# Four partial sums in DRAM instead of two for the expert outputs of a mixture-of-experts layer

### What does this kernel compute?

```python
x = x + xattn(layernorm(x), ctx)            # 16 heads, latent keys and values of width 64
h = layernorm(x)
w, idx = top_k(softmax(h @ router_w.T + bias), 4)   # 16 experts
w = w / sum(w)
out_e = (silu(h @ gate[e]) * (h @ up[e])) @ down[e] # 256 -> 224 -> 256
x = x + sum over the 4 chosen experts of w * out_e
```

### What was edited?

Four sums `acc0` to `acc3` replace `even` and `odd`; tile j goes to sum j mod 4. An add waits for the add four tiles earlier. Sum 0 starts as the attention's output, the other three as zeros. At the end SyncE reads sums 1 and 3, ScalarE's queue sums 0 and 2, and VectorE makes three passes of four chunks each: 0 and 1, then 3, then 2. `SUMC` and `SUMD` lie in SBUF that earlier stages no longer use; `KR` and `KVT` become two halves of one tensor for this.

```diff
+NA = 4
         def nth_add(q, j):
-            return 16 * (UN // 2 * q + j // 2 + 1)
+            return 16 * (UN // NA * q + j // NA + 1)
@@ SyncE
-            sp.dma_start(odd[0:B * S, :].rearrange("(t p) i -> p t i", p=P), ZERO[:, :].unsqueeze(1).to_broadcast([P, T, D])).then_inc(zeroed, 16)
+            for a in range(1, NA):
+                sp.dma_start(acc[a][0:B * S, :].rearrange("(t p) i -> p t i", p=P),
+                             ZERO[:, :].unsqueeze(1).to_broadcast([P, T, D])).then_inc(zeroed, 16)
...
             for c in range(CH):
-                sp.dma_start(SUMB[:, c, :], chunk(odd, c)).then_inc(part_in[1][c], 16)
+                sp.dma_start(SUMB[:, c, :], chunk(acc[1], c)).then_inc(part_in[1][c], 16)
+            sp.wait_ge(added[3], sp.to_reg(adds(used, 3)))
+            for c in range(CH):
+                sp.dma_start(SUMD[:, c, :], chunk(acc[3], c)).then_inc(part_in[3][c], 16)
             for c in range(0, CH, 2):
-                sp.wait_ge(summed, c + 1)
+                sp.wait_ge(summed[2], c + 1)
                 sp.dma_start(chunk(out, c), SUMA[:, c, :]).then_inc(merged, 16)
@@ GpSimd
-                met((scaled, g + 1), (idx_ready, g + 1), (added[j % 2], nth_add(q, j - 2)))
-                gp.indirect_dma_start(out=even if j % 2 == 0 else odd,
+                met((scaled, g + 1), (idx_ready, g + 1), (added[j % NA], nth_add(q, j - NA)))
+                gp.indirect_dma_start(out=acc[j % NA],
@@ ScalarE
             act.wait_ge(added[0], act.to_reg(adds(used, 0)))
             for c in range(CH):
-                act.dma_start(SUMA[:, c, :], chunk(even, c)).then_inc(part_in[0][c], 16)
+                act.dma_start(SUMA[:, c, :], chunk(acc[0], c)).then_inc(part_in[0][c], 16)
+            act.wait_ge(added[2], act.to_reg(adds(used, 2)))
+            for c in range(CH):
+                act.dma_start(SUMC[:, c, :], chunk(acc[2], c)).then_inc(part_in[2][c], 16)
@@ VectorE
             for c in range(CH):
-                for a in range(2):
-                    dve.wait_ge(part_in[a][c], 16)
-                dve.tensor_tensor(SUMA[:, c, :], SUMA[:, c, :], SUMB[:, c, :], ALU.add).then_inc(summed, 1)
+                dve.wait_ge(part_in[0][c], 16)
+                dve.wait_ge(part_in[1][c], 16)
+                dve.tensor_tensor(SUMA[:, c, :], SUMA[:, c, :], SUMB[:, c, :], ALU.add).then_inc(summed[0], 1)
+            for c in range(CH):
+                dve.wait_ge(part_in[3][c], 16)
+                dve.wait_ge(summed[0], c + 1)
+                dve.tensor_tensor(SUMA[:, c, :], SUMA[:, c, :], SUMD[:, c, :], ALU.add).then_inc(summed[1], 1)
+            for c in range(CH):
+                dve.wait_ge(part_in[2][c], 16)
+                dve.wait_ge(summed[1], c + 1)
+                dve.tensor_tensor(SUMA[:, c, :], SUMA[:, c, :], SUMC[:, c, :], ALU.add).then_inc(summed[2], 1)
```

More of the change, by code:

```diff
@@ L75, in build @@
         TRC = CN[:, C_TRC:C_TRC + E]
-        KR = sb("KR", [P, B, DC])
-        KVT = sb("KVT", [P, B, L])
+        KV_SUM = sb("KV_SUM", [P, 2 * B * DC])
+        KR = KV_SUM[:, 0:B * DC].rearrange("p (b d) -> p b d", b=B)
+        KVT = KV_SUM[:, B * DC:].rearrange("p (b l) -> p b l", b=B)
         QREG = sb("QREG", [P, H * CQ])
@@ L160, in build @@
         SUMA = M[:, :, :, :].rearrange("p c h d -> p (c h d)").rearrange("p (c i) -> p c i", c=CH)
+        SUMC = QREG[:, 0:T * D].rearrange("p (c i) -> p c i", c=CH)
+        SUMD = KV_SUM[:, :].rearrange("p (c i) -> p c i", c=CH)
         SUMB = N[:, :, :].rearrange("p q i -> p (q i)").rearrange("p (c i) -> p c i", c=CH)
@@ L190, in build @@
         padded, mask_ready, floored = sem("padded"), sem("mask_ready"), sem("floored")
-        part_in = [[sem(f"part{a}{c}") for c in range(CH)] for a in range(2)]
-        summed, warm = sem("summed"), sem("silu_table")
+        part_in = [[sem(f"part{a}{c}") for c in range(CH)] for a in range(NA)]
+        summed, warm = [sem(f"summed{k}") for k in range(NA - 1)], sem("silu_table")
         lg_done, lg_read, rt = sem("lg_done"), sem("lg_read"), sem("router_step")
@@ L199, in build @@
         xg_done, xg_evac = sem("xg_done"), sem("xg_evac")
-        scaled, added, merged = sem("scaled"), [sem("added_even"), sem("added_odd")], sem("merged")
+        scaled, added, merged = sem("scaled"), [sem(f"added{a}") for a in range(NA)], sem("merged")
         gu_done, silu_done, act_done = sem("gu_done"), sem("silu_done"), sem("act_done")
@@ L205, in build @@
         rows = nc.dram_tensor("rows", (ROWS + P, XR), F32, kind="Internal").ap()
-        even, odd = (nc.dram_tensor(n, (ACC, D), F32, kind="Internal").ap() for n in ("even", "odd"))
+        acc = [nc.dram_tensor(f"acc{a}", (ACC, D), F32, kind="Internal").ap() for a in range(NA)]
         def nth_gather(q, j):
@@ L241, in adds, with chunk @@
         def adds(used, a):
-            return (((used & (P - 1)) + (1 - a)) >> 1) * 16
+            return (((used & (P - 1)) + (NA - 1 - a)) >> 2) * 16
         def positive(n):
             return not isinstance(n, int) or n > 0
-        def chunk(acc, c):
-            return acc[0:B * S, :].rearrange("(p t) i -> p (t i)", p=P).rearrange("p (c i) -> p c i", c=CH)[:, c, :]
+        def chunk(whole, c):
+            return whole[0:B * S, :].rearrange("(p t) i -> p (t i)", p=P).rearrange("p (c i) -> p c i", c=CH)[:, c, :]
         block = es.enter_context(nc.Block())
@@ L280, in _ @@
             sp.wait_ge(setup, 2)
-            sp.dma_start(odd[0:B * S, :].rearrange("(t p) i -> p t i", p=P), ZERO[:, :].unsqueeze(1).to_broadcast([P, T, D])).then_inc(zeroed, 16)
+            for a in range(1, NA):
+                sp.dma_start(acc[a][0:B * S, :].rearrange("(t p) i -> p t i", p=P),
+                             ZERO[:, :].unsqueeze(1).to_broadcast([P, T, D])).then_inc(zeroed, 16)
             def store(t):
                 sp.wait_ge(x1_done, t + 1)
-                sp.dma_start(even[t * P:(t + 1) * P, :], X[:, t, :]).then_inc(x1_stored, 16)
+                sp.dma_start(acc[0][t * P:(t + 1) * P, :], X[:, t, :]).then_inc(x1_stored, 16)
             def scattered(n):
@@ L402, in _ @@
             gp.wait_ge(x1_stored, 16 * T)
-            gp.wait_ge(zeroed, 16)
+            gp.wait_ge(zeroed, 16 * (NA - 1))
             def met(*waits):
                 waits = [(s, n if isinstance(n, int) else gp.to_reg(n)) for s, n in waits if positive(n)]
-                gp.wait_ge(zeroed, 16)
+                gp.wait_ge(zeroed, 16 * (NA - 1))
                 for s, n in waits:
@@ L415, in add @@
                     return
-                met((scaled, g + 1), (idx_ready, g + 1), (added[j % 2], nth_add(q, j - 2)))
-                gp.indirect_dma_start(out=even if j % 2 == 0 else odd,
+                met((scaled, g + 1), (idx_ready, g + 1), (added[j % NA], nth_add(q, j - NA)))
+                gp.indirect_dma_start(out=acc[j % NA],
                                       out_offset=bass.IndirectOffsetOnAxis(ap=IDX[:, j % UN:j % UN + 1], axis=0),
                                       in_=YW[:, j % UN, :], in_offset=None,
-                                      compute_op=ALU.add).then_inc(added[j % 2], 16)
+                                      compute_op=ALU.add).then_inc(added[j % NA], 16)
             for k in range(PH):
@@ L561, in index @@
                 if positive(n):
-                    act.wait_ge(added[j % 2], n)
+                    act.wait_ge(added[j % NA], n)
                 if isinstance(g, int) and g < PH:
@@ L636, in _ @@
             for c in range(CH):
-                act.dma_start(SUMA[:, c, :], chunk(even, c)).then_inc(part_in[0][c], 16)
+                act.dma_start(SUMA[:, c, :], chunk(acc[0], c)).then_inc(part_in[0][c], 16)
+            act.wait_ge(added[2], act.to_reg(adds(used, 2)))
+            for c in range(CH):
+                act.dma_start(SUMC[:, c, :], chunk(acc[2], c)).then_inc(part_in[2][c], 16)
             for c in range(1, CH, 2):
-                act.wait_ge(summed, c + 1)
+                act.wait_ge(summed[2], c + 1)
                 act.dma_start(chunk(out, c), SUMA[:, c, :]).then_inc(merged, 16)
@@ L851, in weigh @@
                 if positive(nth_add(q, j - UN)):
-                    dve.wait_ge(added[j % 2], nth_add(q, j - UN))
+                    dve.wait_ge(added[j % NA], nth_add(q, j - UN))
                 dve.tensor_scalar(YW[:, j % UN, :], bank[4 + j % 2][:, 0:D], WC[:, j % UN:j % UN + 1], None,
```

### What does the profiler show before the change?

One profiled execution on the slowest core, in us unless ns is written; L12 is line 12 of the kernel. 1 busy time (PEld: TensorE's weight loads), 2 busy tenths in 40 slices (PEclk: granted clock), 3 DMA queues, 4 the chain that ended last, 5 costly groups with the idle time before them and its releaser, 6 DMA issues.

```text
span 259.3 us, 6631 instructions
## 1 busy us (share of the span) xinstructions
PE 230.2 (89%) x2022; PEld 172.6 (67%) x2023; DVE 117.7 (45%) x415; ACT 127.5 (49%) x497; POOL 113.7 (44%) x101
## 2 busy tenths in 40 slices
PE   8769979999999999999969999999999999999200
PEld 6668958888888888885646566666666666666100
DVE  0453381447658585766558532332333233333104
ACT  1516285876868687687134243444434444444000
POOL 2151000011647254373576765665654564565600
PEclk9979999999999999999999999999999999999855
DMA  7999999999853021127221597565665665434587
GB/s 238 392 413 419 298 304 427 427 293 225 259 188 108 23 89 46 64 77 206 86 86 65 97 226 125 94 119 86 105 102 70 118 105 65 61 41 45 60 258 251
DMA packets 22366, 43.82 MB, mean 169 GB/s; under 512 B 2768, under 2 KB 17104, under 8 KB 21840
## 3 DMA queue, kind: packets, MB, share of 16 engines
q1 hardware_dynamic: 13456, 29.75, 36.1%
q0 software_dynamic: 7152, 9.59, 22.1%
q10 hardware_dynamic: 1728, 4.10, 4.3%
HBM read 28.33 MB, written 15.11 MB: 167 GB/s over the span
## 4 chain that ended last, share of the span: by engine, by line
PE 70%; DMA 12%; DVE 4%; ACT 4%; issue 4%; POOL 2%; SPq 1%; ACTq 1%; POOLq 0%; DVEq 0%
PE bank L1216 19%; PE bank L1048 11%; PE bank L1242 11%; PE bank L1103 5%; DMA WORK<-kcqp_b 5%; ACT WORK L504 4%; PE bank L1076 4%; PE bank L1066 4%; DMA even<-WORK,IDX 3%; PE bank L1089 3%; PE bank L1205 3%; PE bank L1231 3%; DMA M<-even 2%; PE bank L992 2%; POOL rows L388 2%
## 5 line engine op out<-in xcount | busy, mean ns | idle before, releaser
L1216 PE MATMUL bank<-WGU,XNT 128*128 (+1 forms) x156 | 65.0, 539 | 0.0
L388 POOL DMA_INDIRECT rows<-XE,PLACE x32 | 32.1, 1003 | 34.6 <-DVE PLACE L797 25.5
L418 POOL DMA_INDIRECT even<-WORK,IDX x20 | 31.2, 1561 | 22.0 <-ACT IDX L566 13.1
L1242 PE MATMUL bank<-STAGE,CA 112*128 (+1 forms) x156 | 40.1, 380 | 0.0
L504 ACT ACTIVATE WORK<-bank,NM 128x64 f32<-128x64 f32 x128 | 38.1, 352 | 3.2 <-DVE NM L685 3.1
L418 POOL DMA_INDIRECT odd<-WORK,IDX x19 | 29.6, 1556 | 20.0 <-ACT IDX L566 9.3
L1216 PEld LDWEIGHTS bank<-WGU,XNT 128*128 128x128 f32 x156 | 26.5, 190 | 14.5 <-issue 14.5
L1103 PE MATMUL bank<-N,WORK 128*128 128x256 f32 x128 | 31.5, 390 | 0.9 <-ACT WORK L440 0.9
L440 ACT ACTIVATE XNT<-bank 128x256 f32<-128x256 f32 (+1 forms) x44 | 17.8, 404 | 29.5 <-PE bank L1205 29.5
L843 DVE TENSOR_TENSOR WORK<-WORK,bank 128x224 f32<-128x224 f32 x39 | 15.1, 386 | 37.8 <-ACT WORK L586 37.7
L586 ACT ACTIVATE WORK<-bank 128x224 f32<-128x224 f32 x39 | 13.9, 358 | 37.1 <-PE bank L1216 37.1
(11 more groups left out here) (130 smaller groups left out, 302.1 us busy)
## 6 DMA issues: line engine op xcount, KB each, us to landing
WGU<-wgu SPq DMA_DIRECT2D x1, 7168.0 KB, 29.6
XNF<-rows SPq DMA_DIRECT2D x40, 136.5 KB, 2.4
STAGE<-wd SPq DMA_DIRECT2D x1, 3584.0 KB, 36.0
rows<-PADR SPq DMA_DIRECT2D x1, 2184.0 KB, 24.7
STAGE<-wq SPq DMA_DIRECT2D x4, 512.0 KB, 15.3
STAGE<-woT SPq DMA_DIRECT2D x2, 1024.0 KB, 20.3
WORK<-kcqT_a SPq DMA_DIRECT2D x2, 512.0 KB, 9.2
X<-x ACTq DMA_DIRECT2D x2, 512.0 KB, 8.9
```

The lines of the kernel that those rows point to most:

```text
L388: gp.indirect_dma_start(out=rows, out_offset=bass.IndirectOffsetOnAxis(ap=PLACE[:, t % XB, k:k + 1], axis=0), in_=XE[:, t % XB, :], in_off ...
L418: gp.indirect_dma_start(out=even if j % 2 == 0 else odd, out_offset=bass.IndirectOffsetOnAxis(ap=IDX[:, j % UN:j % UN + 1], axis=0), in_=Y ...
L1216: last = pe.matmul(bank[2 + j % 2][:, 0:2 * F], XGT[:, j % 2, c, :], WGU[:, bass.ds(e, 1), c, :].rearrange("p a f -> p (a f)"), start=(c = ...
L1242: last = pe.matmul(bank[4 + j % 2][:, 0:D], ACT_T[:, j % 2, c, :], WD[:, bass.ds(e, 1), c, :].rearrange("p a f -> p (a f)"), start=(c == 0 ...
```

### How fast was the old version?

| | before |
|---|---|
| time, median of 3 | 266.39 us (263.67 to 266.44) |
| the profiled execution's own time | 261.15 us |
| its span in the profile | 259.3 us |
| TensorE busy | 230.2 us (89%) |
| VectorE, ScalarE, GpSimd busy | 117.7, 127.5, 113.7 us |
| TensorE's share of the chain that ended last | 70% |
| waits of TensorE from 130 to 245 us | 2.6 us in three waits, none of them for an add or for VectorE's scaling |
| adds to `even` and `odd` | 20 and 19, GpSimd busy 1.56 us each, landing 3.8 us after issue (median) |
| GpSimd's waits from 150 us for an earlier add to land | 5.2 us (`odd`, 4 times), 2.2 us (`even`, 2 times) |
| zeros to `odd` | issued at 36.1 us, landed 39.0 us later |

### What happened to the run time?

Change in run time: +2.4%.

The change makes the kernel slower: 269.25 us median of four executions (268.34 to 270.25) against 265.03 us (263.4 to 266.44), a ratio of 1.024 with a 95% interval of 1.0186 to 1.0295, which is 6.4 us of 265.0 us (4.9 to 7.8). The ratio leaves out executions over 1.5% slower than the fastest of the same kernel, the medians do not.

The account below looks back on a forecast made before the run. TensorE was taken to bound the expert phase, so the change acts only behind the last matmul: 266.4 us, plus 0.9 for reads less the earlier add's gain, plus 0.1 for stores, gave 267.4 us, range 265.0 to 269.6.

Parts of the forecast that it names:

- TensorE bounds the expert phase and does not wait for the adds: Expert phase: TensorE stays on the chain until 239.17 us, waiting for no add; removing GpSimd's 7.4 us of waits moves nothing.
- each add is issued before the next tile's result is scaled: Middle of the expert phase: the ground given for calling GpSimd's 7.4 us of waits slack.
- The last add is issued earlier: Behind the last matmul: issued at about 244.2 us against 245.16, 0.9 us gained, landing some 4.7 us later at about 249.0.
- The reads: End of kernel: 4.2 MB at 342 GB/s take 12.3 us; last chunk in at about 256.8 us against 255.93.
- The vector passes and the stores: Behind the last chunk: one vector add of 0.69 us, a store of about 2.7 us, +0.1 for four stores close together.
- The zeros are free: Before the adds: 2 MB more zeros, from 36 us on, over 60 us before the first add needs them, cost nothing.
- The strongest way to a slower time: End: reads at 296 GB/s, say, vector passes stacking up, zeros delaying attention: about 270 us; slower by over 1% had 0.18.
- zeros that hold up attention: Attention: part of the slower case of about 270 us, in which the further zeros delay attention by a microsecond.

### Why was the prediction wrong?

The prediction was 267.4 us, about 1.0 us slower than a median of 266.4 us, and gave 0.75 to a change within 1%. Measured were 269.25 against 265.03 us, a ratio of 1.024 (1.019 to 1.030). The main cause was foreseen in kind and taken far too small: the end of the kernel now reads four sums in place of two and adds them in three vector passes in place of one. From the start of the last scaling (VectorE's scaling of the last expert tile) to the end, the tail, the kernel before takes 17.9 to 18.5 us in three profiles (one of them with further zeros), the changed one 25.4 us. With the tiles still added to four sums, but only two sums read, it took 18.2 us; with the tiles added to two sums as before, but four sums read and three passes, 22.6 us, and that kernel was 1.7% slower than before.

**TensorE bounds the expert phase and does not wait for the adds: right.** GpSimd's waits for earlier adds disappeared and the expert phase became no shorter. In two traces of kernels with four-way adds (one with VectorE's adds chunk by chunk, one with a single vector pass) the last scaling started at 241.5 and 242.5 us, in two of the kernel before at 241.4 and 242.3. One ground given for it was too strong, that each add is issued before the next tile's result is scaled: in the kernel before three scalings had started, at 138.7 to 143.24 us, before the first add at 144.26 us, and VectorE twice waited for an add, 0.8 us in all. TensorE waited for none of this.

**The last add is issued earlier: right, and worth nothing.** It was issued 3.0 us after the last scaling in place of 3.8. But it then took 7.2 us to land in place of 4.7, where 4.7 had been assumed. The reads of sums 0, 1 and 3 were issued before it had landed, and of the 7.2 us the first 4.4 passed before any of its packets moved (246.06 to 250.5 us). It landed 10.3 us after the last scaling, before 8.5 (249.90 less 241.36): 1.7 us later and not 0.9 earlier. With only two sums read it did land 1.7 us earlier (6.8 us after the last scaling), and still the tail was no shorter: the two reads then overlapped, and the last chunk came in 7.9 us behind the add in place of 6.0.

**The reads: wrong by size, and this is the step that failed.** The prediction took 342 GB/s, the best slice of the profile before, as the rate from the first read on: 12.3 us for 4.2 MB, and the last chunk 0.9 us later than before. Measured, the 4.2 MB took 16.3 us (246.26 to 262.5 us, where the last chunk of sum 2 landed), and the last chunk of sum 3, just before it at 262.30 us, landed 19.3 us after the last scaling in place of 14.6, which is 4.7 us later. The first read did start as foreseen, 3.2 us after the last scaling. Then adds and reads together moved only 180 GB/s for 5.7 us, with the DMA engines 87% busy, and after that 374 GB/s for 9.0 us with no slack. The kernel before had shown the slow start: 188 GB/s for 3.9 us from its first read on. With all four sums read and a single vector pass the last chunk landed 19.3 us after the last scaling too, and that kernel's tail of 22.95 us kept 4.8 us of the loss.

Why the start is slow stays open. Packets of adds explain it in part at most: they took 64% of the engines' time from 246.26 to 248.14 us, but from there to 250.5 us ScalarE's queue, with sum 0, moved data alone, 183 GB/s with its packets taking 69% of the engines' time. The four sums were read over two queues, SyncE's and ScalarE's. The Trainium skill, in DMA: Bandwidth & Descriptors, section Issuing engines are not separate DMA queues, says that DMAs run on the same 16 engines and interleave whichever engine starts them. The trace agrees from 257 to 259 us, where the two queues moved 0.36 and 0.42 MB side by side, 388 GB/s in all; it does not show it from 248.14 to 252 us, where SyncE's queue had reads issued and moved two packets. With four sums read, a 256 KB read took 6.6 to 8.4 us at the median, in the three profiles of the kernel before 4.0 to 5.0 us.

**The vector passes and the stores: a term that was almost left out.** The prediction counted one add of 0.69 us behind the last chunk, and 0.1 us for four stores close together. Measured, the end followed 6.1 us behind the last chunk of sum 3 in place of 3.4. The last two sums, 3 and 2, come in together, so the four adds of the pass over sum 2 stand behind those of the pass over sum 3, and no store can go out until then; before, half of the output was under way while the last chunks were still coming in. With the second and third pass left out, and all four sums still read, the tail was 2.4 us shorter. With the tiles added to two sums, where the last sum came in well behind the one before it, the end followed its last chunk by 3.7 us in spite of three passes.

The two pieces of the tail add up: the last chunk of sum 3 landed 4.7 us later, and what follows took 2.7 us more; 7.4 us in all.

**The zeros are free: right.** The kernel before with 2 MB more of zeros measured 0.999 (0.995 to 1.003).

The strongest way to a slower time that the prediction named, a lower read rate with the passes stacking up, about 270 us, is near to what happened: the 4.2 MB in 16.3 us are a mean of about 258 GB/s, though the rate was low only at the start and above 342 GB/s later. Its other half, zeros that hold up attention, is not.

What stays open, besides the slow start: the kernel with tiles added to four sums and two sums read was 1.0% slower than before (0.4 to 1.6%) with a tail no longer than before. The zeros do not explain it, and two traces of kernels with four-way adds show no longer expert phase. In the profiles of the change, of that kernel, and of the one with tiles added to two sums and four sums read, a group of four matmuls behind an idle of TensorE ran at the lower clock, 3.02 to 3.19 us in place of 1.67; it was absent from other traces of both kinds of adds, so no cause is claimed. The order of the reads was not tried either: the last add to sum 3 was issued at 239.54 us and landed 3.8 us later, at about 243.3, but SyncE's queue first waited for sum 1 until 248.14 us and read sum 3 behind it. Whether reading sum 3 first would shorten the end was not measured.

### What carries over to other kernels?

A dependency that shows up as waits on an engine with slack is not worth breaking up if every further copy must be read back at the end: here 7.4 us of GpSimd's waits were removed, of which the end could gain 0.8 us, and 2 MB more of reads and eight more vector adds came after it. Cost a drain (the reads and stores that are left when the computation is done) from its slow start, not from its best slice: here 4.2 MB took 16.3 us, where the best slice of the profile before gave 12.3. Draw up which sums land together: vector adds that overlapped the reads before can all end up behind them. An earlier issue need not be an earlier landing: here the last add was issued 0.8 us sooner after the last scaling and landed 1.7 us later.

### What did the runs show of the hardware?

An indirect add of 128 rows of 1 KB landed after 3.8 us at the median of all 39. The last one took 3.9 to 4.9 us in the kernels that read two sums, and 7.2 us in the change, 7.1 us with VectorE's adds by chunk, 8.5 us with one vector pass and 8.2 us with tiles added to two sums, each time with 256 KB reads issued from two queues before it landed. In the change its 144 packets all moved after 250.5 us, more than 4 us after its issue.

The first reads of a drain moved far less than the later ones: in the change ScalarE's queue alone moved 183 GB/s from 248.14 to 250.5 us at 69% of the engines' time, and from 252 us on the reads moved 374 GB/s at full engines. What makes the difference was not isolated.

Adding all three terms chunk by chunk did not make the tail shorter (26.0 against 25.4 us): VectorE took its adds in program order, and one that waited 2.4 us for its chunk held back first adds of the other chunks, whose data had landed.
